# First norm by single token tiles, eight modulation weight buffers, tables behind x, and the second head's weights behind two rope turns

## The edit

The first norm runs one token tile at a time on all three engines: statistics, scale, normalising, 16 transposes and four evictions per tile, each eviction now four feature chunks of one tile instead of one chunk of four tiles. One gemv follows every third tile (five in this stage instead of six). The shift/scale weights get eight buffers instead of six. The constant tables are issued behind all x tiles instead of behind the eighth. The loads of the second head's weights wait until two rope turns are done. For head 0, VectorE drains two V tiles before the first rope and one each before and behind the third.

```diff
 UP_ORDER = [(hc, hf) for hf in range(2) for hc in range(3)] + \
            [(hc, hf) for hc in range(3, NHC) for hf in range(2)]
 UP_NO = {u: k for k, u in enumerate(UP_ORDER)}
-MOD_SLOT = [i % 6 for i in range(32)] + [i % 4 for i in range(64)]
+MOD_SLOT = [i % 8 for i in range(32)] + [i % 4 for i in range(64)]
+
+MOD_AFTER = {3: 0, 6: 1, 9: 2, 12: 3, 15: 4}
 MOD_VAL, MOD_PRIOR = [], []
 _cnt, _lastin = {}, {}
 for _i, _s in enumerate(MOD_SLOT):
...
 
     c0_ld, c1_ld, wg_ld = sem("c0_ld"), sem("c1_ld"), sem("wg_ld")
     x_ld = [sem(f"x_ld{i}") for i in range(4)]
-    wm_ld = [sem(f"wm_ld{i}") for i in range(6)]
+    wm_ld = [sem(f"wm_ld{i}") for i in range(8)]
     w_ld = [sem(f"w_ld{i}") for i in range(2)]
     sw_ld = [sem(f"sw_ld{i}") for i in range(2)]
     wo_ld = [sem(f"wo_ld{i}") for i in range(NDC)]
...
     bnst = V_(SC0 + 10496, [128, 4, 4, 6], F32)
     XN_OFF = [B + 12288, B + 16384, B + 20480, B + 57472]
     xn = [V_(o, [128, D], BF16) for o in XN_OFF]
-    WM_OFF = [DD + 16384 + 4096 * i for i in range(4)] + [B + 45184, B + 28672]
+    WM_OFF = [DD + 16384 + 4096 * i for i in range(4)] + [B + 45184, B + 28672, B + 49280, B + 53376]
     wm_sb = [V_(o, [128, NDC, 128], BF16) for o in WM_OFF]
 
     wo_sb = V_(A, [128, NDC, NDC, 128], BF16)
...
                 e.wait_ge(xn_rdy, t - 3)
             e.dma_start(out=x_sb[:, t % 4, :], in_=xtok[t * 128:(t + 1) * 128, :]
                         ).then_inc(x_ld[t % 4], 16)
-        for t in range(8):
+        for t in range(NDC):
             load_x(t)
         for dst, src in ((cos, cos_c), (sin, sin_c), (eexp, eexp_c), (tri, tri_c), (am, am_c),
                          (cmpadd, cmpadd_c), (curadd, curadd_c),
                          (swam.rearrange("p a n -> p (a n)"), swam_c)):
             e.dma_start(out=dst, in_=src).then_inc(c1_ld, 16)
-        for t in range(8, 16):
-            load_x(t)
 
         for h in range(H):
             for i in range(3):
...
             for part in range(3):
                 e.dma_start(out=wqkv_sb[:, h % 2, part], in_=wqkv[h, :, part]
                             ).then_inc(w_ld[h % 2], 16)
-        for c in range(6):
+        for c in range(8):
             load_mod(c)
         load_qkv(0)
         e.dma_start(out=wg_sb, in_=wg).then_inc(wg_ld, 16)
-        for c in range(6, 32):
+        for c in range(8, 32):
             load_mod(c)
         e.wait_ge(xt_full, 64)
+        e.wait_ge(rope_done, 2)
         load_qkv(1)
         for h in range(H):
             for k in range(4):
...
                 "SC": sc_tile, "T": t_tile, "MG": mg_tile}
 
 
-        def xt_window(w):
-            e.wait_ge(xn_rdy, 4 * w + 4)
-            for dc in range(NDC):
-                b = w * NDC + dc
-                if b >= 6:
-                    p = b - 6
-                    if p % 2 == 0:
-                        e.wait_ge(xt_evA, p // 2 + 1)
-                    else:
-                        e.wait_ge(xt_evV, p // 2 + 1)
+        def xt_tile(t):
+            e.wait_ge(xn_rdy, t + 1)
+            for i in range(4):
+                b = 4 * t + i
+                if b >= 6 and b % 2 == 0:
+                    e.wait_ge(xt_evA, (b - 6) // 2 + 1)
+                elif b >= 6:
+                    e.wait_ge(xt_evV, (b - 6) // 2 + 1)
                 for k in range(4):
+                    dc = 4 * i + k
                     mm = e.matmul(bank(b % 6)[:, k * 128:(k + 1) * 128],
-                                  xn[k][:, dc * 128:(dc + 1) * 128], ident,
+                                  xn[t % 4][:, dc * 128:(dc + 1) * 128], ident,
                                   start=True, stop=True)
                 mm.then_inc(xt_full, 1)
 
...
                 mm.then_inc(gm_done, 1)
 
         e.wait_ge(c0_ld, 32)
-        xt_window(0)
-        e.wait_ge(silu_rdy, 1)
-        gemv(0)
-        xt_window(1)
-        gemv(1)
-        gemv(2)
-        xt_window(2)
-        gemv(3)
-        gemv(4)
-        xt_window(3)
-        gemv(5)
+        for t in range(NDC):
+            xt_tile(t)
+            if t == 3:
+                e.wait_ge(silu_rdy, 1)
+            if t in MOD_AFTER:
+                gemv(MOD_AFTER[t])
         e.wait_ge(xt_evA, 32)
         e.wait_ge(xt_evV, 32)
         for dc in range(NDC):
-            if 6 <= dc + 1 < NDC:
+            if 5 <= dc + 1 < NDC:
                 gemv(dc + 1)
             if dc == 0:
                 e.wait_ge(w_ld[0], 48)
...
         e.wait_ge(c0_ld, 32)
         e.activation(silu1, csb, AF.Exp, scale=-1.0).then_inc(silu_e, 1)
 
-        def rstd_of(w):
-            e.wait_ge(st_rdy, w + 1)
-            e.activation(rstd1[:, 4 * w:4 * w + 4], mv[:, 4 * w:4 * w + 4, 1], AF.Ln, bias=epsv
-                         ).then_inc(act_ln, 1)
-            e.wait_ge(act_ln, w + 1)
-            e.activation(rstd1[:, 4 * w:4 * w + 4], rstd1[:, 4 * w:4 * w + 4], AF.Exp,
-                         scale=-0.5).then_inc(rs_rdy, 1)
+        def xt_out(t):
+            for i in (0, 2):
+                b = 4 * t + i
+                e.wait_ge(xt_full, b + 1)
+                e.activation(hT[:, 4 * i:4 * i + 4, t * 128:(t + 1) * 128],
+                             bank(b % 6).rearrange("p (c n) -> p c n", c=4), AF.Copy
+                             ).then_inc(xt_evA, 1)
         e.wait_ge(init_rdy, 4)
-        for w in range(4):
-            rstd_of(w)
-            e.wait_ge(nm_rdy, w + 1)
-            if w >= 1:
-                e.wait_ge(xt_full, 16 * w)
-            for k in range(4):
-                t = 4 * w + k
-                e.activation(xn[k], x_sb[:, k, :], AF.Identity, bias=nmr[:, t:t + 1],
-                             scale=rstd1[:, t:t + 1]).then_inc(xn_rdy, 1)
-            for dc in range(0, NDC, 2):
-                b = w * NDC + dc
-                e.wait_ge(xt_full, b + 1)
-                e.activation(hT[:, dc, w * 512:(w + 1) * 512], bank(b % 6), AF.Copy
-                             ).then_inc(xt_evA, 1)
+        for t in range(NDC):
+            e.wait_ge(st_rdy, t + 1)
+            e.activation(rstd1[:, t:t + 1], mv[:, t, 1:2], AF.Ln, bias=epsv).then_inc(act_ln, 1)
+            e.wait_ge(act_ln, t + 1)
+            e.activation(rstd1[:, t:t + 1], rstd1[:, t:t + 1], AF.Exp, scale=-0.5
+                         ).then_inc(rs_rdy, 1)
+            e.wait_ge(nm_rdy, t + 1)
+            if t >= 4:
+                e.wait_ge(xt_full, 4 * (t - 3))
+            e.activation(xn[t % 4], x_sb[:, t % 4, :], AF.Identity, bias=nmr[:, t:t + 1],
+                         scale=rstd1[:, t:t + 1]).then_inc(xn_rdy, 1)
+            if t >= 1:
+                xt_out(t - 1)
+        xt_out(15)
 
         def drain(t):
             kind, n, i = t
...
         e.tensor_tensor(silu, silu1, csb, ALU.mult).then_inc(silu_rdy, 1)
         lnk = 2
 
-        def stats1(w):
+        def stats1(t):
             nonlocal lnk
-            for k in range(4):
-                t = 4 * w + k
-                e.wait_ge(x_ld[k], 16 * (w + 1))
-                for q in range(4):
-                    e.bn_stats(out=bnst[:, k, q, :], in_=x_sb[:, k, q * 512:(q + 1) * 512]
-                               ).then_inc(dve_ln, 1)
-                    lnk += 1
-                e.wait_ge(dve_ln, lnk)
-                mm = e.bn_aggr(out=mv[:, t, :], in_=bnst[:, k])
-                mm.then_inc(dve_ln if k < 3 else st_rdy, 1)
-                lnk += k < 3
+            e.wait_ge(x_ld[t % 4], 16 * (t // 4 + 1))
+            for q in range(4):
+                e.bn_stats(out=bnst[:, t % 4, q, :], in_=x_sb[:, t % 4, q * 512:(q + 1) * 512]
+                           ).then_inc(dve_ln, 1)
+                lnk += 1
+            e.wait_ge(dve_ln, lnk)
+            e.bn_aggr(out=mv[:, t, :], in_=bnst[:, t % 4]).then_inc(st_rdy, 1)
+
+        def xt_out(t):
+            for i in (1, 3):
+                b = 4 * t + i
+                e.wait_ge(xt_full, b + 1)
+                e.tensor_copy(hT[:, 4 * i:4 * i + 4, t * 128:(t + 1) * 128],
+                              bank(b % 6).rearrange("p (c n) -> p c n", c=4)
+                              ).then_inc(xt_evV, 1)
 
         def mod_evac(dc):
             e.wait_ge(gm_done, 2 * dc + 2)
...
             e.tensor_copy(modv[:, dc:dc + 1], bank(6 + dc % 2)[:, 1:2]).then_inc(mod_ev, 1)
 
         stats1(0)
-        for w in range(4):
-            e.wait_ge(rs_rdy, w + 1)
-            e.scalar_tensor_tensor(nmr[:, 4 * w:4 * w + 4], mv[:, 4 * w:4 * w + 4, 0], -1.0,
-                                   rstd1[:, 4 * w:4 * w + 4], ALU.mult, ALU.mult
-                                   ).then_inc(nm_rdy, 1)
-            if w < 3:
-                stats1(w + 1)
-            for dc in range(1, NDC, 2):
-                b = w * NDC + dc
-                e.wait_ge(xt_full, b + 1)
-                e.tensor_copy(hT[:, dc, w * 512:(w + 1) * 512], bank(b % 6)
-                              ).then_inc(xt_evV, 1)
-            for dc in ((0,), (1, 2), (3, 4), (5,))[w]:
-                mod_evac(dc)
+        for t in range(NDC):
```

(21 more changed lines are left out.)

## The program it belongs to

```python
mod = (silu(c) @ wmod).reshape(4, 6, 1, -1)        # c: (4, 2048), wmod: (2048, 12288)
sa, ca, ga, sb, cb, gb = (mod[:, i] for i in range(6))
ga, gb = clip_away_from_zero(ga), clip_away_from_zero(gb)
h = layernorm(x) * (1 + ca) + sa                   # x: (4, 2048, 2048)
x = x + ga * attn(h, Wq, Wk, Wv, Wg, Wo)           # 16 heads of 128, rope on q and k; compressed,
                                                   # selected and window branches, gated
h = layernorm(x) * (1 + cb) + sb
x = x + gb * ((gelu(h @ w_gating[0]) * (h @ w_gating[1])) @ w_linear)
```

## Baseline

| what | before |
|---|---|
| time, median of 3 | 2581.45 us |
| profiled execution: time, and span of its slowest core | 2581.41 us, 2579.9 us |
| spans of the 8 cores | 2570.9 to 2579.9 us |
| TensorE busy over the span | 2362.7 us (92%) |
| TensorE busy from 0 to 240 us | 89.32 us |
| share of the chain of waits, 0 to 260 us: transfers of x, of wmod | 30.0%, 17.7% |

### Its profile

One profiled execution on the slowest core, in us unless ns is written; L12 is line 12 of the kernel. 1 busy time (PEld: TensorE's weight loads), 2 busy tenths in 40 slices (PEclk: granted clock), 3 DMA queues, 4 the chain that ended last, 5 costly groups with the idle time before them and its releaser, 6 DMA issues.

```text
span 2579.9 us, 43038 instructions; the slowest of 8 cores (2570.9 to 2579.9 us)
## 1 busy us (share of the span) xinstructions
PE 2362.7 (92%) x17322; PEld 1321.9 (51%) x17616; DVE 601.2 (23%) x1344; ACT 520.9 (20%) x864; POOL 138.7 (5%) x261
## 2 busy tenths in 40 slices
PE   0256999999999999879899999999999999999999
PEld 0234667776677766634344444444444444444444
DVE  3443343333433334314501001001011010000000
ACT  1421333333333333314400000000000000000000
POOL 0010000000000000100000000000000000000000
PEclk9867999999999999989999999999999999999999
DMA  9777444455444552784243443443443448554520
GB/s 234 182 118 143 75 75 75 79 95 100 75 75 81 95 98 51 130 197 136 58 88 68 79 82 69 92 85 70 78 82 70 78 82 151 121 120 106 117 72 33
DMA packets 62447, 252.57 MB, mean 98 GB/s; under 512 B 7984, under 2 KB 8496, under 8 KB 47920
## 3 DMA queue, kind: packets, MB, share of 16 engines
q0 software_dynamic: 37008, 184.76, 41.4%
q1 hardware_dynamic: 25248, 65.03, 8.1%
HBM read 405.15 MB, written 16.78 MB: 164 GB/s over the span
## 4 chain that ended last, share of the span: by engine, by line
PE 85%; DMA 8%; DVE 3%; issue 2%; ACT 2%; SPq 0%; DVEq 0%; ACTq 0%; POOL 0%; POOLq 0%
PE PS L849 33%; PE PS L865 17%; PE PS L564 12%; PE PS L578 7%; PE PS L827 3%; DMA ARENA<-xtok 3%; PE PS L744 3%; PE PS L773 2%; PE PS L736 2%; DMA ARENA<-xoT 2%; DMA ARENA<-wmod 2%; DMA ARENA<-ARENA 1%; ACT ARENA L893 1%; PE PS L637 1%; DVE ARENA L1019 1%
## 5 line engine op out<-in xcount | busy, mean ns | idle before, releaser
L849 PE MATMUL PS<-ARENA 128*128 128x512 bf16 x4014 | 882.9, 380 | 14.2 <-ACT ARENA L959 9.9
L849 PEld LDWEIGHTS PS<-ARENA 128*128 128x128 bf16 x4096 | 401.2, 98 | 495.7 <-issue 14.5
L865 PE MATMUL PS<-ARENA 128*128 128x512 bf16 x2007 | 440.0, 379 | 2.2
L564 PE MATMUL PS<-ARENA 128*128 128x512 bf16 x1379 | 339.8, 380 | 3.4 <-issue 0.2
L865 PEld LDWEIGHTS PS<-ARENA 128*128 128x128 bf16 x2048 | 200.4, 98 | 241.6
L943 ACT ACTIVATE ARENA<-PS 128x512 bf16<-128x512 f32 x352 | 209.7, 597 | 461.1 <-PE PS L744 308.9
L1254 DVE TENSOR_TENSOR ARENA<-ARENA,PS 128x512 bf16<-128x512 bf16 x128 | 88.0, 688 | 779.5 <-ACT ARENA L993 779.5
L578 PE MATMUL PS<-ARENA 128*128 128x128 bf16 x4096 | 253.5, 219 | 3.2 <-DVE ARENA L1111 3.2
L578 PEld LDWEIGHTS PS<-ARENA 128*128 128x128 bf16 x4096 | 235.3, 98 | 5.6 <-issue 3.4
L993 ACT ACTIVATE ARENA<-PS 128x512 bf16<-128x512 f32 x128 | 76.3, 597 | 788.2 <-PE PS L849 787.8
L564 PEld LDWEIGHTS PS<-ARENA 128*128 128x128 bf16 x1440 | 133.0, 98 | 128.5 <-issue 1.6
(11 more groups left out here) (106 smaller groups left out, 1279.4 us busy)
## 6 DMA issues: line engine op xcount, KB each, us to landing
ARENA<-wu POOLq DMA_DIRECT2D x64, 1024.0 KB, 7.8
ARENA<-wmod POOLq DMA_DIRECT2D x96, 512.0 KB, 13.0
ARENA<-wl POOLq DMA_DIRECT2D x32, 1024.0 KB, 8.9
ARENA<-wqkv POOLq DMA_DIRECT2D x48, 512.0 KB, 14.2
ARENA<-xtok SPq DMA_DIRECT2D x16, 1024.0 KB, 14.8
ARENA<-ARENA SPq DMA_DIRECT2D x96, 128.0 KB, 2.4
ARENA<-wo POOLq DMA_DIRECT2D x16, 512.0 KB, 32.9
ARENA<-xoT SPq DMA_DIRECT2D x32, 256.0 KB, 3.0
```

The lines of the kernel that those rows point to most:

```text
L564: mm = e.matmul(bank(F_BANK[t]), wqkv_sb[:, n % 2, part, dc, :], hT[:, dc, i * 512:(i + 1) * 512], start=(dc == 0), stop=(dc == NDC - 1))
L849: mm = e.matmul(bank(2 * (k % 4) + proj), wu_sb[:, hc % 3, proj, dc, :], h2[:, hf, dc, :], start=(dc == 0), stop=(dc == NDC - 1))
L865: mm = e.matmul(bank((2 * dc + hf) % 8), wl_sb[u % 8][:, hl, :], act_at(part * 32 + hl)[:, hf * 512:(hf + 1) * 512], start=(part == 0 and ...
```

## Expected

DMA transfers, with holes left by four-tile windows, were taken to bound the first 247 us; gains of 32 us (norm stage), 2 us (tail) and 2 us (half swap) sum to 36 us, giving 2546 us, range 2533 to 2562.

## Measured

New time over old: 0.9857, so faster.

The changed kernel takes 2543.07 and 2545.55 us against a median of 2581.36 us before: ratio 0.9857, 95% interval 0.9833 to 0.988, so 36.9 us less (0.0143 of 2581.36). Two further executions, in which the cores of one die were granted a lower clock (0.86 to 0.90), are left out. The profiled execution took 2543.07 us with a span of 2541.5 us; the spans of the eight cores are 2533.0 to 2541.5 us.

A forecast was written before the change was run, and what follows sets the result against it.

The forecast's parts named there:

- the forecast sum, 36 us: Whole kernel: 32 us from the norm stage, 2 us from the tail behind it, 2 us from the first half swap.
- Transfers limit the start, and the windows leave holes in them.: First 247 us: transfers are the limit; windows of four tiles leave some 39 us of idle slices up to about 156 us.
- The norm stage would end at 124 us instead of 156, a gain of 32 us.: Norm stage, up to the first shift/scale pass: becomes DMA-bound and ends at about 124 us instead of 156, 32 us gained.
- the 8 us: End of the norm stage: about 8 us behind the last x tile, added to the busy transfer time.
- The stretch to the last product would get 2 us shorter.: Tail from 156 to 214 us: fourteen weight tiles left, 45 us at 163 GB/s; it loses perhaps 2 us.
- Tables worth 5 us, by their bytes.: Norm stage: taking the tables out saves 5 us, for 1.6 MB at 336 GB/s.
- Eight buffers as good as six.: Shift/scale weights: eighteen tiles are loaded ahead with six buffers as with eight, fourteen are left.
- Hold and new order worth 2 us.: First half swap, 9.40 us before: short once loads are held, but two V tiles of 3.75 us run first; 2 us gained.
- The held weights of the second head came in time, as forecast: Second head's weight loads: their 1.5 MB should land just before it is needed.
- The strongest way to the other side: Start: weight queue takes engines from x, gemvs stall transposes, second head's weights late; about 2584 us; within 0.2% 0.04, slower 0.03.

## Review

### Why the prediction was right, and which terms were off

The main cause of the 36.9 us is that x is released, loaded and normalised one tile at a time, in a stream with nothing else in it. The loads of x no longer wait for a whole window of work: the statistics, normalising and transposes between them on the chain of waits fell from some 60 to some 21 us. With the windows of four tiles put back alone, the kernel takes 0.9991 of the time before, so the other three parts are worth nothing that can be measured without the tile-wise norm; with the tile-wise norm alone it takes 0.991 (23.2 us less), and with everything but the tables' new place 0.9905. With six buffers in place of eight and all else changed it takes 0.987, and with hold and order undone and all else changed 0.9863, both not told apart from 0.9857. So tile-wise norm and tables together should be nearly all of the gain; these two without the others were not run.

That the forecast sum, 36 us, came so close is in part luck: the norm stage gained 8 us more than forecast, the stretch behind it 3 us less, and some 3 us of the difference between the two slowest cores did not reach the total.

- *Transfers limit the start, and the windows leave holes in them.* Right. The holes are gone; the transfers run at full share from 6 to 168 us, and VectorE's wait for x fell from 68.0 to 38.3 us. With half of the shift/scale weights not loaded and the instructions the same, the kernel was 33.6 us shorter still, nearly all of it behind the first pass, so there transfers are the limit and not the engines' chain. One detail was wrong: the buffers of x are released one by one, as each tile is normalised; what the window holds back is the start of the normalising, which waits for all four tiles.
- *The norm stage would end at 124 us instead of 156, a gain of 32 us.* The mechanism held, the size was too small: it ends at 115.5 us, a gain of 40.3. The sum was 117 us of transfers, less 5 us for the tables, plus 4 us at the start and 8 us behind the last x tile. The term that fails is the 8 us: it was added as if the queues stood still meanwhile. The last x tile landed at 105.81 us and the first pass began 9.7 us later, but the transfers ran on at a share of 1.04, with bytes that the 117 us already held. Without this term the sum gives 116 us. Fewer bytes were not the reason: 27.70 MB were moved by 116 us, against 29.12 MB by 156 us before, or 27.1 MB without the tables. The weight queue (q0) by 156 us before, and both queues by 116 us now (packets, MB, share of 16 engines):

```profile
q0 software_dynamic: 2880, 10.16, 41.1%
...
q0 software_dynamic: 2695, 9.53, 51.9%
q1 hardware_dynamic: 2935, 18.09, 47.4%
```

The two queues had nearly equal shares of the engines, and nearly as many packets, while both had work. The Trainium skill's page "DMA: Bandwidth & Descriptors", section "Queues, rings and completion order", says that each DMA engine takes turns between the queues it has work for; these shares agree.

- *The stretch to the last product would get 2 us shorter.* Wrong: it took 58.8 us instead of 57.7. The forecast had eighteen weight tiles loaded by the first pass and fourteen left. Without the first head's weights and the gates' (1.77 MB), the lines above leave 14.8 tiles of 0.524 MB loaded (16.0 before), so that 17.2 were left, and 0.79 MB of tables moved beside them. The sum over both stretches, 34 us forecast, came out at 39.2 (213.54 to 174.35 us).
- *Tables worth 5 us, by their bytes.* Too small, and of the wrong kind; they are also 2.06 MB and not 1.6, which would have made it 6 us. Putting them back in the middle of x costs 12.4 us of the total, because they hold the x queue up while the weights run ahead, and later both queues run dry. A price by bytes leaves out that their small packets take turns with the large ones of the weights: from 70 to 80 us 463 packets of the queue of x and tables moved 0.20 MB, and 467 packets of the weight queue 1.60 MB. In the kernel before they held up no load of x: they were issued by 56.18 us, and the next x load waited for its buffer until 72.33 us.
- *Eight buffers as good as six.* Nearly so: with six the stretch to the last product was 64.1 us instead of 58.8, but the times (0.987 against 0.9857) do not tell the two apart.
- *Hold and new order worth 2 us.* Of that size: undone together they cost 1.5 us of the total, not told from none, and 2.9 us at the transposes of core 0. The first rope turn starts at 187.79 us, behind the second V drain, which had waited for TensorE until 187.18 us; a shorter swap alone could not have moved it further. The held weights of the second head came in time, as forecast: they were issued at 192.4 us, and TensorE shows no wait for them from 195 to 260 us.
- *What the total kept.* The 40.3 us at the transposes compare core 2 before with core 0 after; core by core the gain is 32.2 to 42.2 us, in the median 37.9 us. Of this, 36.9 us are in the total by the ratio; where the last us went is open.

The strongest way to the other side was that the weight queue takes the engines from x, the products stall the transposes and the second head's weights come late. It did not come about: the weight queue took 51.9% of the engines, but with up to four x tiles requested the share left was enough for a tile about every 6 us, and the products are 0.84 us of the chain before the first pass. With the tables in the middle of x, the first part of it is seen: from 60 to 80 us the transfers were at full share (1.04) and VectorE had 1.17 us of work.

### What to carry to other kernels

Release and request a streamed input in pieces as small as the engines take them (here one tile instead of four), and look at the strip of transfers for holes before counting bytes: the holes are the gain. Keep everything that is needed later out of the queue that feeds the stream, even if it is only 2 MB, and judge its place by what is held behind it and by its packets, not by its bytes. A price "bytes over rate" for one part is good only as long as some queue has work at every moment; when two queues share the engines, say first which of them will have moved what by the end of the stage.

### What the hardware showed that was not expected

While both had work, the two queues moved about equal numbers of packets, not of bytes. Beside the weights, a table of 64 KB took almost as long as one of 512 KB: with the tables in the middle of x, the 64 KB ones landed about 3.6 us apart and the 512 KB ones 4 to 5 us apart (issue plus time to landing).

The issue of the last of eight table loads took 9.32 us with the tables in the middle of x, and 9.15 us in the changed kernel, while the issues before it took 0.4 to 0.7 us; what it waits for the profile does not say. It made the next x load at most 6.9 us late; the larger part of the 26.0 us by which that tile came late goes with the tables' own transfer.

TensorE's granted clock stayed at 1.00 (2.4 GHz) through the norm stage of the changed kernel, with 6.8 to 9.7 us of transposes and products in each 20 us after the first, where before it was 0.62 and 0.53 between 100 and 140 us, with 5.2 and 5.6 us of work in 20. One stretch before and one after (length, then busy us and instructions of each engine, granted clock, DMA share, GB/s):

```profile
120.00:140.00 20.00, 5.61 (x100) 5.55 (x100) 13.19 (x25) 2.78 (x6) 0.66 (x2) 0.53 0.48 145
...
100.00:120.00 20.00, 9.66 (x85) 6.45 (x84) 13.50 (x28) 8.39 (x13) 1.21 (x2) 1.00 1.03 225
```

In the changed kernel it fell to 0.52 (about 1.2 GHz) in the stretch from 140 to 160 us, in which TensorE waited for weights. The chain speaks against the clock as the cause of the gain: on that of the kernel before, the transposes of a window took 4.00 us at 1.00 (from 64.77 us) as at 0.53 (from 134.39 us).
